# An attention kernel on one core: sums copied out at the group's end, eight-column bank openers, one conjunction for four heads

**Profiler page.** One profiled execution on the slowest core, in us unless ns is written; L12 is line 12 of the kernel. 1 busy time (PEld: TensorE's weight loads), 2 busy tenths in 40 slices (PEclk: granted clock), 3 DMA queues, 4 the chain that ended last, 5 costly groups with the idle time before them and its releaser, 6 DMA issues. The chain is left out here.

```text
span 2778.9 us, 114965 instructions
## 1 busy us (share of the span) xinstructions
PE 2595.8 (93%) x49857; PEld 2047.8 (74%) x49857; DVE 2195.7 (79%) x8059; ACT 1539.3 (55%) x1622; POOL 151.9 (5%) x267
## 2 busy tenths in 40 slices
PE   4669989989989989999899899699999999999999
PEld 4559989989989989999899899544444444444444
DVE  5769989989989999989999999886555556555554
ACT  3469979989989989979979999321000000000000
POOL 1101100001001001000111000000000000000000
PEclk9779999999999999999999999799999999999999
DMA  7967646656656656656656412200000000000000
GB/s 113 155 136 123 100 83 106 102 100 99 103 100 95 103 105 99 99 100 93 100 106 96 74 48 62 104 1 1 0 0 0 0 0 1 31 1 30 0 31 15
DMA packets 79298, 188.62 MB, mean 68 GB/s; under 512 B 8544, under 2 KB 17760, under 8 KB 79200
## 3 DMA queue, kind: packets, MB, share of 16 engines
q0 software_dynamic: 36864, 67.13, 25.5%
q1 hardware_dynamic: 42336, 120.41, 13.3%
HBM read 371.66 MB, written 17.17 MB: 140 GB/s over the span
## 5 line engine op out<-in xcount | busy, mean ns | idle before, releaser
L575 ACT ACTIVATE MK<-SN,TB 128x1024 fp8e5<-128x1024 f32 x1328 | 1388.8, 1139 | 27.8 <-DMA SN<-srow 23.8
L511 PE MATMUL acc<-XR,MK 128*128 128x66 f16 x32768 | 1039.8, 195 | 1.4 <-issue 1.0
L511 PEld LDWEIGHTS acc<-XR,MK 128*128 128x128 fp8e5 x32768 | 1028.8, 98 | 1.6 <-issue 1.6
L820 PE MATMUL sum<-ED,HS 128*128 128x512 fp8e5 x4096 | 893.4, 380 | 0.7 <-issue 0.4
L963 DVE TENSOR_SCALAR ED<-PK 128x128 uint16 (+1 forms) x4096 | 461.8, 187 | 376.0 <-PE sum L820 376.0
L820 PEld LDWEIGHTS sum<-ED,HS 128*128 128x128 f16 x4096 | 401.3, 98 | 481.7 <-issue 7.8
L634 DVE TENSOR_TENSOR MK<-MK,AU 128x1536 uint16<-128x1536 uint16 x512 | 486.7, 951 | 54.2 <-ACT MK L575 54.1
L621 DVE TENSOR_SCALAR MK<-SN,NT 128x1024 fp8e5<-128x1024 f32 x720 | 520.3, 747 | 11.7 <-DMA SN<-srow 11.7
L511 PE MATMUL acc<-XR,AU 128*128 128x99 f16 x8192 | 400.9, 211 | 18.8 <-DMA XR<-xs 13.2
L511 PEld LDWEIGHTS acc<-XR,AU 128*128 128x128 fp8e5 x8192 | 385.8, 99 | 28.7 <-issue 21.9
L116 POOL DMA_DIRECT2D CA<-in_adj x256 | 150.3, 589 | 1370.1 <-PE PKP L131 1363.4
(11 more groups left out here) (118 smaller groups left out, 687.7 us busy)
## 6 DMA issues: line engine op xcount, KB each, us to landing
XR<-xs SPq DMA_DIRECT2D x128, 528.0 KB, 3.7
CA<-in_adj POOLq DMA_DIRECT2D x256, 256.0 KB, 10.0
SN<-srow SPq DMA_DIRECT2D x8, 2048.0 KB, 14.2
xs<-X SPq DMA_DIRECT2D x4, 2112.0 KB, 15.5
PK<-in_x SPq DMA_DIRECT2D x8, 512.0 KB, 12.0
XG<-in_x SPq DMA_DIRECT2D x8, 512.0 KB, 5.8
x<-XG SPq DMA_DIRECT2D x8, 512.0 KB, 6.6
H1T<-x SPq DMA_DIRECT2D x8, 512.0 KB, 6.8
```

The lines of the kernel that those rows point to most:

```text
L511: return pe.matmul(acc[:, bank, col:col + rhs.free_size()], lhs, rhs, start=False, stop=False, skip_group_check=True)
L575: c = act.activation(MK[:, n % MASKS, h, :], SN[:, g % 2, h, :], ACT.Relu, bias=TB[:, n, h:h + 1], scale=BIG, saturate=False)
L820: mm = pe.matmul(acc[m][:], HS[:, n, part, :], edges, start=(n == 0 and part == 0), stop=(n == NB - 1 and part == 1))
```

**Starting point.**

| what | value |
|---|---|
| time, median of 3 runs | 2780.52 us (2779.11 to 2781.48) |
| profiled execution: time, span | 2780.72 us, 2778.9 us |
| granted TensorE clock, mean | 0.971 |
| PE busy | 2595.8 us (93%) |
| DVE busy | 2195.7 us (79%) |
| ACT busy | 1539.3 us (55%) |
| PE waits for the last copy (L554 after L649), waits view, 150 to 1750 us | 49.1 us in 7 waits, longest 7.0 |
| DVE waits for ACT's comparison (L634 after L575), same view | 54.1 us in 29 waits, longest 6.3 |

**Reference program.**

```python
h = jnp.maximum(_layernorm(x, axis=-1), 0.0)
# attention, per head; x1 = x + the four heads side by side
energy = leaky_relu(s_src[:, :, None] + s_dst[:, None, :], 0.2)
energy = jnp.where(adj[None] > 0, energy, NEG_INF)
h_prime = jnp.einsum('hij,hjd->hid', softmax(energy, -1), h)
# then x1 + layer(layer(relu(layernorm(x1)))), with
layer(h) = relu(h @ w_self.T + (adj @ h) @ w_neigh.T)
```

**Patch.** The sums of a group are copied out right after the first comparison of the next group has been issued, by both copying engines, where it was after block 3. `clear` opens each bank with a product of eight columns in place of 512. On VectorE one conjunction covers all four heads, waiting for both engines' comparisons, and the exclusive or is issued after the next block's comparison.

```diff
@@ -59,7 +59,6 @@
 H1MAX = 2.0 ** 15
 SLOTS = 4
 MASKS = 8
-EARLY = 3
 CHUNK = 4
 GW = PLANES * P
 XH = HEADS - 1
@@ -435,7 +434,7 @@
         MK = sb("MK", [P, MASKS, HEADS + 1, GW], F8)
         SN = sb("SN", [P, 2, HEADS, GW], F32)
         X = sb("XR", [P, TURN, 2, HEADS, 2 * HC], F16)
-        ZERO = sb("ZERO", [P, 512], F16)
+        ZERO = sb("ZERO", [P, P], F16)
         EV = sb("EV", [P, PLANES, PLANEW], F32)
         XG = sb("XG", [P, HEADS, PLANES, HD], F32)
         SM = sb("SM", [P, 2, PLANES, HEADS], F32)
@@ -548,10 +547,11 @@
 
             def clear(g):
 
+
                 pe.wait_ge(ev_dve, g * 5 + 5)
                 pe.sem_inc(waited, 1)
                 for bank in range(ACC_BANKS):
-                    pe.matmul(acc[:, bank, :], ZERO[:, 0:P], ZERO[:], start=True, stop=False, skip_group_check=True)
+                    pe.matmul(acc[:, bank, 0:8], ZERO[:], ZERO[:, 0:8], start=True, stop=False, skip_group_check=True)
 
             pe.sem_inc(masks_free, MASKS)
             pe.wait_ge(zero_set, 1)
@@ -590,7 +590,7 @@
             for g in range(OCT):
                 for n in range(NB):
                     compare(g, n)
-                    if n == EARLY and g > 0:
+                    if n == 0 and g > 0:
                         copy_acc(g - 1)
                     if n in KEEP_AT and g + 1 < OCT:
                         packing.keep(act, g * 8 + 8 + KEEP_AT[n], g + 1, 8 * KEEP_AT[n])
@@ -622,17 +622,23 @@
                                           ALU.is_gt, ALU.mult, saturate=False)
                 c.then_inc(gt_dve, 1)
 
-            def mask(g, n):
+            def mask_parts(n):
+                m = MK[:, n % MASKS].bitcast(U16)
+                return m, AU[:, n // CHUNK % 2, n % CHUNK].rearrange("p r w -> p (r w)")
+
+            def above(g, n):
                 N_ = g * NB + n
                 if n % CHUNK == 0:
                     dve.wait_ge(unpacked, 2 * N_ + PLANES)
-                m = MK[:, n % MASKS].bitcast(U16)
-                edges = AU[:, n // CHUNK % 2, n % CHUNK].rearrange("p r w -> p (r w)")
+                m, edges = mask_parts(n)
                 dve.wait_ge(gt_dve, N_ + 1)
-                dve.tensor_tensor(m[:, XH], m[:, XH], edges, ALU.bitwise_and).then_inc(above_ready, 1)
                 dve.wait_ge(gt_act, N_ + 1)
-                dve.tensor_tensor(m[:, 0:XH], m[:, 0:XH], edges.unsqueeze(1).broadcast_to([P, XH, GW // 2]), ALU.bitwise_and)
-                dve.wait_ge(above_ready, N_ + 1)
+                dve.tensor_tensor(m[:, 0:HEADS], m[:, 0:HEADS], edges.unsqueeze(1).broadcast_to([P, HEADS, GW // 2]),
+                                  ALU.bitwise_and).then_inc(above_ready, 1)
+
+            def below(g, n):
+                m, edges = mask_parts(n)
+                dve.wait_ge(above_ready, g * NB + n + 1)
                 dve.tensor_tensor(m[:, HEADS], m[:, XH], edges, ALU.bitwise_xor).then_inc(masks_ready, 1)
 
             def copy_acc(g):
@@ -699,21 +705,19 @@
             compare(0, 0)
             for g in range(OCT):
                 for n in range(NB):
-                    mask(g, n)
+                    above(g, n)
                     if n < NB - 1:
                         compare(g, n + 1)
                     elif g + 1 < OCT:
                         compare(g + 1, 0)
+                    below(g, n)
                     q = g * (NB // CHUNK) + n // CHUNK + 1
                     if n % CHUNK >= 2 and q < OCT * (NB // CHUNK):
                         for b in range(4):
                             unpack(q, 4 * (n % CHUNK - 2) + b)
-                    if g > 0:
-                        if n == EARLY:
-                            copy_acc(g - 1)
-                        if n in EP_AT:
-                            epilogue(g - 1, EP_AT[n])
-            copy_acc(OCT - 1)
+                    if g > 0 and n in EP_AT:
+                        epilogue(g - 1, EP_AT[n])
+                copy_acc(g)
             for i in range(EP):
                 epilogue(OCT - 1, i)
```

**Estimate beforehand.** TensorE was taken to set the attention stage's pace, losing time at seven group boundaries. Six boundaries at 6.5 us and one at 4 sum to 43 us less: 2737 us, range 2722 to 2756.

**Effect.** Run time went down by 1.4%.

The changed kernel takes 2739.81 us (median of 4 runs, 2739.39 to 2741.34) against 2779.82 us before (4 runs, 2779.03 to 2781.48): 40.0 us less, a ratio of 0.9858 with a 95% interval of 0.9845 to 0.987. The forecast was 2737 us with a range of 2722 to 2756.

The account below looks back on a forecast made before the run.

Parts of the forecast that it names:

- A boundary costs 10 to 11 us: Attention stage, each of seven group boundaries: 7.02 us idle, 3.15 us of openers, first 64 edge products 4.07 us against 3.09.
- The wait falls to about 1.6 us: TensorE's idle time at a boundary, 7.02 us before: only about 1.2 us of copies and the handover remain.
- The openers shrink from 3.15 to 0.4 us: TensorE's seven bank-opening products at each boundary: 3.15 us with 512 columns, about 0.4 us after the change.
- About 2 us a group come back as waits for masks in the first four blocks: Behind each boundary: both mask engines arrive with no lead, TensorE eats four blocks in 8.11 us, so it waits about 2 us.
- The cheaper masks only let VectorE rebuild its lead: VectorE's mask work: gains 0.1 to 0.2 us a block, not directly seen by TensorE, but rebuilds the lead despite the epilogue.
- Six boundaries at 6.5 us each: The sum's main term: six of the seven group boundaries in the attention stage each save 6.5 us.
- The last group gains 4 us: Last group of the attention stage: without packing its masks are nearly the limit, so it gains less, about 4 us.
- The strongest way to the other side: Without a lead, the epilogue's roughly 11 us starve TensorE: 12 us a boundary, not 11; 2788 us; slower given 0.06.

**Why the prediction was right, and where a step missed.**

**The main cause.** The kernel is 40.0 us faster because TensorE now stands still for 1.43 us at each of seven boundaries between groups where it stood still for 7.02, and because VectorE's masks got cheap enough to keep up without the lead (finished masks that TensorE has not yet used) that the earlier copies cost. Copies moved alone brought 20.0 us; cheaper masks alone 4.6; eight-column openers alone 7.9. The change with only its old masks put back is 18.9 us slower than the whole. The two halves need each other: with copies late, VectorE's saved time goes into waits for ScalarE's comparisons (102.9 us in place of 54.1); with copies early and the old masks, TensorE waits 26.5 us for masks, in the whole change 13.5. What the short openers bring beside both was not run by itself.

**A boundary costs 10 to 11 us: right.** From one opening of the banks to the next it was 203.0 us where eight undisturbed turns (of eight source blocks each) are 192.6. But the 4.07 us of its edge products is not every boundary's: at three of the seven they took 3.09 to 3.12, and 3.64 in the mean.

**The wait falls to about 1.6 us: right.** It is 1.43 us at six boundaries and 1.36 at the first.

**The openers shrink from 3.15 to 0.4 us: the size is right, the reason isn't.** They take 0.57 us with the pause behind them. But half of the 3.15 us was not their columns: behind 7 us of idleness they ran at a granted clock of 0.50 (1.2 GHz), and with the copies moved alone, behind 1.43 us, the same 512-column openers took 1.67 us at 1.00. Cut alone, they brought 7.9 us and not seven times 2.6, since the low clock went over to the edge products behind them (4.66 us in place of 3.64, in the mean of seven). With early copies and the old masks they brought 1.1 us in all, within the scatter of the runs: from opening to opening it was 198.82 us with either opener, so what they save is time in which the next masks aren't ready.

**About 2 us a group come back as waits for masks in the first four blocks: right in size, partly wrong in place.** It is 2.4 us. In one group followed turn by turn, about 0.9 come in the first turn. The other 1.4 come in the second and fourth turns, where the epilogue takes VectorE's time: without its operations in groups 0 to 6 a group took 1.2 us less. One block of masks made ahead of the copies, in VectorE's 6.0 us of idleness, took away nearly all of it, 2.3 us a group. At three boundaries the edge products ran at the low clock for 1.5 us longer, and those groups took the same 196.95 us, so there too the masks set the pace.

**The cheaper masks only let VectorE rebuild its lead: the step that was left without a size.** The prediction's sum has no term for them, and it came out because it was made for the kernel with all three parts. A block in which VectorE makes one head's comparison went from 2.32 us (718.77 to 721.09 in the trace of before) to 2.13 us (760.79 to 762.92 after). Before:

```profile
718.77 0.43 DVE L632 TENSOR_TENSOR MK<-MK,AU 128x512 uint16<-128x512 uint16 x1
...
721.09 0.42 DVE L632 TENSOR_TENSOR MK<-MK,AU 128x512 uint16<-128x512 uint16 x1
```

With copies early and openers short, the cheaper masks are worth 1.9 us a group with packing (196.95 us in place of 198.82) and 5.8 in the last (186.8 in place of 192.6).

**Six boundaries at 6.5 us each: near, but not added up.** It was 6.1. The prediction's own terms, some 8 us freed and about 2 given back, make 6.

**The last group gains 4 us: wrong.** It gained nothing, 186.8 us before and after. It has no packing of adjacency, so TensorE needs only 21.9 us a turn (1605.68 to 1627.56 us in the trace of before), and VectorE was busy in 181.4 of its 185.4 us. The windows view of the changed kernel over this group, and TensorE's waits for masks in it:

```profile
core 0: us, PE busy (x) PEld busy (x) DVE busy (x) ACT busy (x) POOL busy (x), PEclk, DMA share, GB/s
...
1546.03:1731.39 185.36, 177.08 (x5127) 175.41 (x5127) 181.36 (x351) 169.91 (x168) 0.00 (x0) 1.00 0.16 50
```

```profile
PE acc L510 <- DVE MK L642: 8.0, 9, 1.7
```

The early boundary let TensorE start sooner, and VectorE then set the end. Without the epilogue operations that group took 178.5 us. This miss, and 6.1 us in each of six groups where 6.5 were forecast, would make the gain 36.6 us. The profiled execution came 2.7 us earlier to its first boundary, and other executions scatter by more than that. So the groups account for less than the 40.0 us measured, no run shows where the rest comes from, and that the total came within 3 us of the forecast is in part luck.

**The strongest way to the other side**, that TensorE without a lead starves for masks until a boundary costs 12 us: the starvation exists, at 2.4 us in a boundary of 4.4. With the copies moved and the masks left as they were it is 3.3 us a group (198.82 us, less eight turns, 1.43 us of wait and 1.5 of openers), still less than the wait removed. In the last group that kernel lost 5.8 us to the one before, which is starvation that won.

**What to carry to other kernels.**

When an engine waits at a boundary, look at what the engine that it waits for does in between, and move the release ahead of that work; then price the lead that this costs, by that engine's time for each step with all its side work, and do it separately for stretches in which the waiting engine is faster. Where the releasing engine would stand idle until it may copy, put just as much of the next group's work ahead of the copies as fits there: here one block, worth another 12 to 13 us. An instruction's long duration behind an idle wait may belong to the wait, so read the granted clock before pricing a cut of the instruction.

**What the hardware showed that was not expected.**

The low clock moved rather than vanished. With 512-column openers behind 7 us of idleness, the clock at one boundary stood at 0.50 in the openers and 0.72 in the edge products; with eight-column openers at 0.50 and 0.61. Taking work away from the slow stretch made the work behind it slower, 4.66 us in place of 3.64 in the mean of seven boundaries.

Behind a wait of only 1.43 us (1.36 at the first boundary) the 512-column openers took 1.67 us at all seven, and the window taken at one of them has a clock of 1.00; yet in some groups of the changed kernel the edge products right behind took 4.5 to 4.6 us (0.62 in 955.74 to 960.20 us) and in others 3.09. The distance between openings was 196.95 us all the same, as the masks set the pace there. With 512-column openers and early copies, and with the change's copies one block later, they took 3.09 at all seven. So the change as a whole did not make the edge products faster: 3.74 us in the mean of seven against 3.64 before. What decides between the two was not tried.
